# Four graph layers on one core: new instruction orders, new PSUM banks, and a padded logits column in layer 1

### Which function is being tuned?

```python
# layer 0: 8 heads, log-adjacency bias, output projection, residual, layer norm
logits = einsum('bhqd,bhkd->bhqk', q, k) / sqrt(32) + log(clip(adj, 1e-8))
x = layer_norm(x + softmax(logits) @ v @ Wo.T + bo)
# layer 1: one head, masked; a row without neighbours gives zero attention
scores = where(adj == 0, -1e18, einsum('bod,bid->boi', q, k) / 16)
attn = where(adj == 0, 0.0, softmax(scores))
x = layer_norm(x + (attn @ x) @ Wc)
# layer 2: 8 heads, bias a_i + c_j + b_g + log(adj + 1e-9), residual
x = softmax(scores + bias) @ V + x
# layer 3: one head, q_i + k_j, mask, leaky ReLU, softmax
masked = q + k.T + (1 - adj) * -1e9
x = softmax(where(masked >= 0, masked, 0.01 * masked)) @ feat_proj + x
```

### What does the change do?

Nothing is computed otherwise except in layer 1: its logits `E1` get a 129th column that holds -1e29, the exponentials go to a new tile `F1` with their sum over 129 columns, and the comparison with `ALL_MASKED` is gone. A row without neighbours has logits near -1e30, so the extra column is its maximum and takes the whole sum.

The addition of the query bias of layer 2 (`q2`) and the high half of `XT3` move from VectorE to ScalarE, the key bias of layer 0 (`k0`) and the high half of `XT1` from ScalarE to VectorE. The diff, cut to its core:

```diff
-ALL_MASKED = 1.0e29
+NO_KEY = -1.0e29
...
-        E1, A1T = sb("E1", G * P), sb("A1T", G * P)
-        NM1, SUM1, INV1, RS1 = sb("NM1", G), sb("SUM1", G), sb("INV1", G), sb("RS1", G)
+        E1, F1 = sb("E1", G, P + 1), sb("F1", G, P + 1)
+        A1T = sb("A1T", G * P)
+        NM1, SUM1, RS1 = sb("NM1", G), sb("SUM1", G), sb("RS1", G)
...
# SyncE: the order of the transfers was adj2, xt, adj1, x, out, adj3, adj0; it becomes
+                if t.has(0):
...
+                    sp.dma_start(X0[:], x_src).then_inc(x_in, 16)
                 if t.has(2):
...
                     sp.dma_start(LNADJ2[:].rearrange("p (g k) -> p g k", g=G), a_src).then_inc(adj2_in, 16)
...
                 if t.has(6):
                     t.apart()
                     t.wait_ge(out_sb, t.now(6))
...
+                if t.has(1):
...
+                    t.wait_ge(t1_sb, t.was(1))
...
+                    sp.dma_start(BIAS1[:].rearrange("p (g k) -> p g k", g=G), a_src).then_inc(adj1_in, 16)
+                if t.has(-1):
...
                 if t.has(0):
                     t.wait_ge(adj0_in, t.was(0), 16)
-                    t.wait_ge(t0_sb[0], t.was(0))
+                    t.wait_ge(t0_sb[3], t.was(0))
...
# TensorE
+                if t.has(1):
+                    t.wait_ge(exp1_sb, t.now(1))
+                    t.wait_ge(out_sb, t.now(4))
+                    t.bank_in_fixed_turns(6, 1)
+                    for g in range(G):
+                        mm = nc.tensor.transpose(work[:, 2, g * P:(g + 1) * P], F1[:, g, 0:P], ident[:])
+                    mm.then_inc(a1t_ps, 1)
                 if t.has(3):
                     t.wait_ge(xt3_lo, t.now(3))
                     t.wait_ge(w1b_sb, t.now(1))
+                    t.bank_in_fixed_turns(4, 2)
+                    project(work[:, 0, 0:D + 2], XT[3], 0, wf3).then_inc(f3a_ps, 1)
+                if t.has(1):
+                    t.wait_ge(a1t_sb, t.now(1))
+                    t.wait_ge(k0_sb, t.now(-1))
+                    t.bank_in_fixed_turns(5, 3)
+                    for g in range(G):
+                        mm = nc.tensor.matmul(work[:, 1, g * D:(g + 1) * D], A1T[:, g * P:(g + 1) * P], W1[:, g, :],
+                                              start=True, stop=True)
+                    mm.then_inc(ct1_ps, 1)
...
-                if t.has(-1):
-                    t.wait_ge(xt0_lo, t.now(-1))
-                    t.wait_ge(xt3_sb, t.now(2))
-                    t.bank_in_fixed_turns(4, 4)
-                    project_t(wk0, 0, 0).then_inc(k0_ps, 1)
                 if t.has(0):
                     t.wait_ge(ot0_lo, t.now(0))
                     t.wait_ge(ot0_lo, t.now(0))
-                    t.bank_in_fixed_turns(7, 4)
-                    for g in range(G):
-                        mm = project(work[:, 3, g * D:(g + 1) * D], OT0, g, wo0)
+                    t.bank_in_fixed_turns(4, 5)
+                    for g in range(G):
+                        mm = project(work[:, 0, g * D:(g + 1) * D], OT0, g, wo0)
                     mm.then_inc(y0_ps, 1)
...
# ScalarE
+                    for g in range(G):
+                        ins = nc.scalar.activation(F1[:, g, :], E1[:, g, :], ACT.Exp, bias=NM1[:, g:g + 1], accum_out=SUM1[:, g:g + 1])
+                    ins.then_inc(exp1_sb, 1)
...
# VectorE
+            nc.vector.memset(E1[:, :, P:P + 1], NO_KEY)
...
-                    nc.vector.reciprocal(INV1[:], SUM1[:]).then_inc(inv1_sb, 1)
-                    t.wait_ge(inv1_sb, t.now(1))
-                    nc.vector.scalar_tensor_tensor(out=RS1[:], in0=NM1[:], scalar=ALL_MASKED, in1=INV1[:], op0=ALU.is_lt,
-                                                   op1=ALU.mult).then_inc(rs1_sb, 1)
+                    nc.vector.reciprocal(RS1[:], SUM1[:]).then_inc(rs1_sb, 1)
...
```

More of the change, by code:

```diff
@@ L426, in turn @@
                     t.wait_ge(e3t_sb, t.now(4))
-                    t.wait_ge(w1a_sb, t.now(1))
-                    t.bank_in_fixed_turns(7, 1)
+                    t.wait_ge(k2_sb, t.was(1))
+                    t.bank_in_fixed_turns(6, 0)
                     for g in range(G):
-                        mm = nc.tensor.matmul(work[:, 3, g * D:(g + 1) * D], E3T[:, g * P:(g + 1) * P], F3[:, g, :],
+                        mm = nc.tensor.matmul(work[:, 2, g * D:(g + 1) * D], E3T[:, g * P:(g + 1) * P], F3[:, g, :],
                                               start=True, stop=True)
                     mm.then_inc(o3_ps, 1)
+                if t.has(-1):
+                    t.wait_ge(xt0_lo, t.now(-1))
+                    t.wait_ge(w1a_sb, t.now(1))
+                    t.bank_in_fixed_turns(7, 2)
+                    project_t(wq0, 0, 3).then_inc(q0_ps, 1)
+                if t.has(2):
+                    t.wait_ge(prob2_sb[0], t.now(2))
+                    t.wait_ge(t0_sb[0], t.now(0))
+                    t.wait_ge(t0_sb[1], t.now(0))
+                    t.bank_in_fixed_turns(0, 1)
+                    t.bank_in_fixed_turns(1, 1)
+                    turn_probs(2, 0).then_inc(et2_ps[0], 1)
+                if t.has(-1):
+                    t.wait_ge(xt0_lo, t.now(-1))
+                    t.wait_ge(t1_sb, t.now(1))
+                    t.bank_in_fixed_turns(5, 2)
+                    project_t(wk0, 0, 1).then_inc(k0_ps, 1)
+                if t.has(3):
+                    t.wait_ge(xt3_lo, t.now(3))
+                    t.wait_ge(q0_sb, t.now(-1))
+                    t.bank_in_fixed_turns(7, 3)
+                    project(work[:, 3, 0:D + 2], XT[3], 1, wf3).then_inc(f3b_ps, 1)
+                if t.has(1):
[5 more added lines that the diff above has]
+                    mm.then_inc(a1t_ps, 1)
                 if t.has(3):
@@ L449, in turn @@
                     turn_probs(2, 1).then_inc(et2_ps[1], 1)
[L450 to L453, removed]
+                if t.has(3):
+                    t.wait_ge(f3a_sb, t.now(3))
+                    t.wait_ge(f3a_sb, t.now(3))
+                    t.bank_in_fixed_turns(4, 3)
                     for g in range(G):
[L455 to L460, removed]
-                    for g in range(G):
-                        mm = nc.tensor.matmul(work[:, 0, g * D:(g + 1) * D], A1T[:, g * P:(g + 1) * P], W1[:, g, :],
-                                              start=True, stop=True)
-                    mm.then_inc(ct1_ps, 1)
@@ L465, in turn @@
[L465 to L488, removed]
+                        mm = nc.tensor.transpose(work[:, 0, g * P:(g + 1) * P], QK3[:, g, 1:2].to_broadcast([P, P]), ident[:])
@@ L489, in turn @@
+                    mm.then_inc(k3_ps, 1)
                 if t.has(0):
@@ L495, in turn @@
                 if t.has(3):
-                    t.wait_ge(f3b_sb, t.now(3))
[L497 to L504, removed]
+                    t.wait_ge(xt3_sb, t.now(3))
+                    t.wait_ge(y1_sb, t.now(1))
+                    t.bank_in_fixed_turns(5, 4)
+                    for g in range(G):
+                        for c in range(C):
+                            mm = nc.tensor.transpose(work[:, 1, g * D + c * P:g * D + (c + 1) * P],
+                                                     XT3[:, c, g * P:(g + 1) * P], ident[:])
+                    mm.then_inc(x3_ps, 1)
+                if t.has(0):
+                    t.wait_ge(prob0_sb[1], t.now(0))
+                    t.wait_ge(et2_sb[1], t.now(2))
+                    t.bank_in_fixed_turns(2, 2)
+                    t.bank_in_fixed_turns(3, 2)
+                    turn_probs(0, 1).then_inc(et0_ps[1], 1)
+                    t.wait_ge(et0_sb[0], t.now(0))
+                    t.wait_ge(v0_sb, t.now(0))
+                    t.wait_ge(u3_sb, t.now(3))
+                    t.bank_in_fixed_turns(4, 4)
+                    values(0, 0, 0).then_inc(ot0_ps[0], 1)
+                if t.has(2):
+                    t.wait_ge(et2_sb[0], t.now(2))
+                    t.wait_ge(v2a_sb, t.now(2))
+                    t.wait_ge(f3b_sb, t.now(3))
+                    t.bank_in_fixed_turns(7, 4)
+                    values(2, 0, 3).then_inc(ot2_ps[0], 1)
+                    t.wait_ge(et2_sb[1], t.now(2))
+                    t.wait_ge(v2a_sb, t.now(2))
+                    values(2, 1, 3).then_inc(ot2_ps[1], 1)
+                if t.has(0):
+                    t.wait_ge(et0_sb[1], t.now(0))
+                    t.wait_ge(v0_sb, t.now(0))
+                    values(0, 1, 0).then_inc(ot0_ps[1], 1)
+                if t.has(1):
+                    t.wait_ge(z1_sb, t.now(1))
+                    t.wait_ge(a1t_sb, t.now(1))
                     t.bank_in_fixed_turns(6, 2)
@@ L653, in turn @@
             def turn(t):
-                if t.has(0):
-                    t.wait_ge(clip0_sb, t.now(0))
-                    nc.scalar.activation(BIAS0[:], BIAS0[:], ACT.Ln).then_inc(bias0_sb, 1)
-                if t.has(2):
-                    t.wait_ge(t2_sb[3], t.now(2))
-                    t.wait_ge(rs2_sb[1], t.was(2))
-                    exps(2, 3).then_inc(exp2_sb[3], 1)
```

(142 more changed lines are left out.)

421 lines of the change are left out of this document (156 added, 265 removed).

### Where does the old version spend its time?

How to read it: one execution, slowest core, us unless ns; L and a number is a source line. 1 busy time by engine, 2 the same in 40 slices (tenths; PEclk the granted TensorE clock), 3 DMA queues, 4 the chain that set the end, 5 groups by cost and what they waited for, 6 DMA issues and landing times. The chain is left out here.

```text
span 2152.2 us, 66287 instructions
## 1 busy us (share of the span) xinstructions
PE 1892.5 (88%) x20264; PEld 1693.4 (79%) x20264; DVE 1732.0 (80%) x7890; ACT 1668.3 (78%) x5970; POOL 1013.7 (47%) x775
## 2 busy tenths in 40 slices
PE   5889899898898899898898899898898898898886
PEld 4778788788788788788788788788788788788775
DVE  3687887887888888888888888888888888888884
ACT  3777887887887887877877877877887877877873
POOL 1454554544544544544544544544544544544541
PEclk9999999999999999999999999999999999999997
DMA  3111111111111111111111111111111111111100
GB/s 108 33 38 32 46 35 41 46 34 42 46 32 44 46 32 42 48 32 41 49 32 41 49 32 41 49 32 41 49 32 41 49 32 41 49 32 41 44 23 25
DMA packets 115717, 88.33 MB, mean 41 GB/s; under 512 B 7520, under 2 KB 105824, under 8 KB 115680
## 3 DMA queue, kind: packets, MB, share of 16 engines
q1 hardware_dynamic: 114528, 85.49, 13.6%
q10 hardware_dynamic: 1152, 2.38, 0.3%
HBM read 71.06 MB, written 16.78 MB: 41 GB/s over the span
## 5 line engine op out<-in xcount | busy, mean ns | idle before, releaser
L649 ACT ACTIVATE E<-E,NM 128x128 f32<-128x128 f32 x2048 | 791.5, 389 | 64.0 <-DVE NM L818 64.0
L1104 POOL TENSOR_TENSOR E<-E,RS 128x1024 f32<-128x1024 f32 x256 | 513.5, 2006 | 309.0 <-DVE RS L990 170.3
L818 DVE CUSTOM_DVE_ANT_0 E<-score_ps,BIAS 128x128 f32<-128x128 f32 x2048 | 456.1, 282 | 44.4 <-PE score_ps L372 44.4
L649 ACT ACTIVATION_READ_ACCUMULATOR E<-E,NM 128x1 f32 x2048 | 386.2, 189 | 0.0
L1130 POOL TENSOR_TENSOR X<-Z,rows 128x512 f32<-128x512 f32 x64 | 81.6, 1274 | 643.4 <-ACT Z L760 643.4
L380 PE MATMUL score_ps<-ident,E 128*128 128x128 f32 x2048 | 273.4, 277 | 26.6 <-POOL E L1104 26.5
L380 PEld LDWEIGHTS score_ps<-ident,E 128*128 128x128 f32 x2048 | 234.4, 143 | 51.0 <-POOL E L1104 43.5
L372 PE MATMUL score_ps<-KT,QT 32*128 32x128 f32 x4096 | 150.2, 282 | 47.7 <-DVE NM L818 44.7
L372 PEld LDWEIGHTS score_ps<-KT,QT 32*128 32x128 f32 x4096 | 127.8, 186 | 70.1 <-issue 56.3
L818 DVE DVE_READ_ACCUMULATOR2_ANT NM<- 128x1 f32 x2048 | 166.1, 81 | 0.0
L314 PE MATMUL work<-XT_hi,s_wk_hi 128*128 128x256 f32 x512 | 149.8, 293 | 14.2 <-DVE XT L829 14.2
(11 more groups left out here) (178 smaller groups left out, 5921.5 us busy)
## 6 DMA issues: line engine op xcount, KB each, us to landing
X0T<-in_xt SPq DMA_DIRECT2D x64, 256.0 KB, 2.6
X<-in_x SPq DMA_DIRECT2D x64, 256.0 KB, 3.1
BIAS<-in_adj SPq DMA_DIRECT2D x128, 128.0 KB, 2.6
out<-OUT SPq DMA_DIRECT2D x64, 256.0 KB, 3.2
LNADJ<-in_adj SPq DMA_DIRECT2D x64, 128.0 KB, 2.1
M<-in_adj SPq DMA_DIRECT2D x64, 128.0 KB, 3.4
rows<-in_rows ACTq DMA_DIRECT2D x1, 768.0 KB, 10.3
raw_wk<-in_wts SPq DMA_DIRECT2D x2, 256.0 KB, 5.0
```

Source lines behind the costliest of these rows:

```text
L649: ins = nc.scalar.activation(E[l][:, r, m, g, :], E[l][:, r, m, g, :], ACT.Exp, scale=-1.0, bias=NM[l][:, j:j + 1], accum_out=SUM[l][:, j: ...
L818: ins = nc.vector.tensor_tensor_reduce(out=E[l][:, r, m, g, :], in0=score_ps[:, r, m, g, :], in1=bias[:, g * P:(g + 1) * P], scale=-1.0, s ...
L1104: return nc.gpsimd.tensor_tensor(E[l][:, 2 * u:2 * u + 2].rearrange("p r c g k -> p (r c g) k"), E[l][:, 2 * u:2 * u + 2].rearrange("p r c ...
```

### What were the times without the change?

| what | value |
|---|---|
| time, median of 3 runs | 2153.69 us (2148.51 to 2156.01) |
| profiled execution: time, span | 2153.95 us, 2152.2 us |
| PE (TensorE) busy | 1892.5 us, 88% |
| DVE (VectorE) busy | 1732.0 us, 80% |
| ACT (ScalarE) busy | 1668.3 us, 78% |
| POOL (GpSimd) busy | 1013.7 us, 47% |
| granted TensorE clock in the mid stretches | 1.00 of full speed |

### What was predicted before the run?

TensorE, busy 88% of the span, was taken to bound the kernel, with only its waits able to shrink: 1.4 + 1.3 - 0.9 is 1.8 to 1.9 us a turn, about 120 us over 64 turns, giving 2032 us (1970 to 2095).

### Did it help?

Change in run time: -8.0%.

The kernel takes 1979.22 us (median of 4 runs, 1979.04 to 1979.41) against 2152.27 us before in the same comparison: a ratio of 0.920, 95% interval 0.919 to 0.922, or 173 us, 2.7 us in each of 64 turns. The profiled execution took 1979.25 us, its span is 1977.5 us.

A forecast was written before the change was run, and what follows sets the result against it.

The forecast's parts named there:

- The wait for the copy: TensorE's wait between layer 1's probability transposes and the product reading them: nearly all of 1.45 us a turn goes.
- the six-matmul product in the gap: TensorE product placed between layer 1's probability transposes and the product reading them, about 0.75 us.
- The store: VectorE's 1.64 us wait for OUT's store goes, as it is issued about half a turn earlier; VectorE gets slack.
- The Wo product: Product with Wo loses 1.5 us of k0's products as cover and awaits the split attention output: 0.9 us new wait a turn.
- The other small waits: TensorE's waits for the logits' banks and for GpSimd shrink by about 1.3 us a turn together.
- The forecast of how it could end slower: Wo product waits 2 us, logits' read-out 1 us later: turn grows about 0.5 us, 2185 us; slower by over 0.3%: 0.09.

### Why was the prediction nearly right, and where it was too small?

The forecast was 2032 us, from 1970 to 2095 us; the kernel takes 1979.2 us, 8.0% less than before. The direction holds, and so does the mechanism as far as it goes: TensorE's waits shrank. The gain was put at 1.85 us a turn and is 2.7 us, because the sum had no place for a second gain, steps of TensorE that overlap better. That the time still lies in the range, near its lower end, is owed to the width of the range and not to the sum.

**The main cause.** In the kernel before, two waits set the turn side by side, and the new orders remove both. One was TensorE's 1.45 us wait for VectorE's copy of layer 1's transposed probabilities (92.7 us in all, now 1.9). The other was VectorE's 1.64 us wait until the previous output had been stored. SyncE issued that store behind a load that waited for layer 1's maxima of the same turn (before: VectorE, then SyncE):

```profile
1032.40 0.42 DVE L985 TENSOR_REDUCE NM<-E 128x2 f32<-128x256 f32 x1
```

```profile
1033.04 0.38 SPq L275 DMA_DIRECT2D BIAS<-in_adj  x1
...
1034.29 0.40 SPq L289 DMA_DIRECT2D out<-OUT  x1
```

The maxima came at 1032.8 us, the store at 1034.3, the output at 1037.6, and behind it on VectorE stood the reciprocal that GpSimd needed for the last probabilities that TensorE transposes. Putting a step of TensorE into the first gap of the old kernel, and nothing else, took 2149.8 us, no change; moving the store alone took 2124.3 us; both together 2081.3 us. So in the old orders these two are worth 68 of the 173 us, and neither gives them alone. In the new kernel either one, undone, costs more: 2052.6 us without the covering step, 2148.3 us with the old order of transfers. The next part that a run shows is a PSUM bank: with layer 3's output product made to wait again for the result whose bank it used to share, the new kernel took 2017.7 us, 38 us more.

**The wait for the copy** was forecast to go, about 1.4 us a turn, and it went. The reason was half wrong: the prediction blamed the comparison of 0.95 us ahead of the copy and expected the padded column to count. With the comparison put back the new kernel took 1984.7 us, 5.5 us more. What counts is the six-matmul product in the gap: without it there the new kernel took 2052.6 us. Nor did the wait have a price by itself: in the old orders, filling that gap won nothing as long as the output waited for its store.

**The store** was forecast to leave VectorE's path, and it did, but the prediction booked that as slack of the second engine, at no price. With the old order of transfers the new kernel took 2148.3 us, as long as the kernel before: by the lengths of its turns, some 120 of these 169 us are the wait for the store, and some 50 us a lower TensorE clock that followed it in about half of the turns. The prediction also had the store half a turn earlier; it is issued 4.7 us ahead of the next output where it was 3.3 us, and that was enough.

**The Wo product** was forecast to lose its cover at 0.9 us a turn. The trace has 46.0 us of wait, 0.72 us a turn. That term was near.

**The other small waits** were put at 1.3 us a turn. The two that were named, for the logits' banks (47.7 us) and for GpSimd (26.6 us), are 1.16 us a turn in all, less than the prediction took off them; the idle time ahead of the same products is now 46.9 and 6.0 us, 0.33 us a turn less. All of TensorE's idle time except the waits for the copy and for Wo fell by some 60 us, 0.94 us a turn (106.0 less 90.8 for the copy, plus 44.7 for Wo). So this term was put too high. In the same way the timeline has 3.2 us of idle time in a turn (32.23 us less 29.05 us busy), where the prediction read 3.5.

**The step that was missing.** All idle time together fell by 106.0 us, 1.66 us a turn, near the 1.8 to 1.9 us of the sum. But the prediction held that the change leaves TensorE's work alone, so that only its waits can shrink. With the same 20264 matmuls TensorE's busy time fell by 68.7 us, 1.07 us a turn, and the sum had put that at nothing. A wait on TensorE costs its idle time and also the end of the step ahead of it, which the next step would have covered. The clearest case is layer 3's output product. Its old bank made it wait for VectorE's copy of W, 0.31 us a turn as a wait (20.0 us); from the start of the step before it to the start of the step after it took 2.67 us, and now takes 1.57. With that one wait put back, the new kernel took 2017.7 us, 38 us more, and the trace showed 0.41 us of idle time in a turn that grew by 0.60 us. This run put back 0.65 of the 1.10 us; the rest lies behind the product, where the old order had a step that waited for VectorE's copy of W's second half (the copy ended at 1031.01 us, the step started at 1031.15).

The Trainium skill, Perfetto Trace Analysis, section "Identifying the Most-Contended Engine", says that matmul busy time is not a good measure of how close TensorE is to its limit, because pipelined instructions look smaller in the trace, and that the share of peak arithmetic and the busy share of weight loads are to be used instead. The trace agrees: weight loads took 1693.4 us before and 1699.4 us after, while matmul busy time fell by 68.7 us; their share of the span rose from 79% to 86%.

**What stays open.** Some 67 us (173 - 68 - 38) were not isolated by a run, and the three parts need not add up, as the first two show. The comparison's share is 5.5 us. The trace shows the value products now in one block of 64 matmuls with 127.3 us of busy time against 141.3 us, GpSimd's probabilities waited for 5.5 us instead of 26.5, and a wait of 14.2 us for XT3 gone. Between the old kernel with both moves and the new one, the largest difference beside layer 3's output product is at the transposes of layer 1's probabilities: 0.72 us to the next step there, of which 0.34 us wait for GpSimd, and 0.14 us now. What each of these is worth is not shown.

The forecast of how it could end slower, a Wo product that waits 2 us and a logits read-out that starts 1 us later, did not come about: the Wo product waits 0.72 us a turn, and the idle time ahead of the score products stayed where it was, 47.7 us before and 46.9 us after. By its own terms (2 and 1 us lost against 2.7 us won) that way gave 0.3 us a turn, about 2173 us, and not 0.5 us and 2185.

### What carries over to other kernels?

In a loop in which all engines wait for one another, do not add up the idle times of the limiting engine: filling one wait of 1.45 us gave nothing here while a store's wait stood beside it, and both together gave 68 us. Look at the queue that issues the transfers as at an engine: a store that is ready early but issued behind a load that waits for this turn's result can set the turn. When a wait of TensorE is priced, measure from the start of the step before it to the start of the step after it, not the idle time.

### What did the runs show of the hardware that was not expected?

With the old order of transfers in the new kernel, TensorE's granted clock fell to 0.50 for 3.4 us after a wait of 2.00 us in one turn, and stayed at 1.00 in another turn whose wait was 1.89 us. The length of this wait does not tell the two kinds of turn apart: in the 28 turns with the fall it was 1.79 to 2.27 us, in the 30 turns without it 1.64 to 2.14 us. What decides is not shown. A wait of one engine there cost more than its length: the turns with the fall took about 1.7 us more. The new kernel itself runs at 1.00 in its middle.

VectorE's subtraction that makes the low half of XT3 has two operands in SBUF. Before, it ran into an addition of GpSimd in SBUF, and took 1.66 us (first two rows: GpSimd, VectorE); after, it runs when GpSimd is idle (third row):

```profile
1026.68 1.29 POOL L1150 TENSOR_TENSOR X<-X,rows 128x512 f32<-128x512 f32 x1
```

```profile
1026.86 1.66 DVE L946 TENSOR_TENSOR XT_lo<-XT,XT_hi 128x512 fp32r<-128x512 f32 x1
```

```profile
1026.94 0.69 DVE L872 TENSOR_TENSOR XT_lo<-XT,XT_hi 128x512 fp32r<-128x512 f32 x1
```

The median of the 64 operations fell from 1.65 to 0.69 us. That makes, as an estimate, 61 of the 92 us by which VectorE's busy time fell (1732.0 to 1640.1 us). The Trainium skill, SBUF — State Buffer, section "SBUF: two separate sides", says that such an operation and one of GpSimd that reads SBUF exclude each other, and that the later one waits until the first has ended. The trace agrees: before, GpSimd's operation ended at 1027.97 us, and VectorE's, which had started at 1026.86, ended 0.55 us later, at 1028.52, near the 0.69 us that it takes undisturbed.
